# The turns of TensorE, ScalarE and VectorE in a four-sequence LM tower, re-ordered with the first sequence's attention ahead

**Trace summary.** How to read it: one execution, slowest core, us unless ns; L and a number is a source line. 1 busy time by engine, 2 the same in 40 slices (tenths; PEclk the granted TensorE clock), 3 DMA queues, 4 the chain that set the end, 5 groups by cost and what they waited for, 6 DMA issues and landing times.

```text
span 361.4 us, 10141 instructions
## 1 busy us (share of the span) xinstructions
PE 337.2 (93%) x3411; PEld 265.3 (73%) x3411; DVE 274.5 (76%) x903; ACT 211.9 (59%) x496; POOL 117.1 (32%) x127
## 2 busy tenths in 40 slices
PE   2999879899999999999999999969997999999996
PEld 2778757477535997449975478735887899999996
DVE  1778789789998993887998978799965674434476
ACT  1249585784767946183465337572327776786772
POOL 7873210032101000500140053425741177776500
PEclk9999989999999999999999999998999999999999
DMA  4599999600000000000000085100113113441072
GB/s 125 150 377 382 328 289 291 184 1 2 0 2 1 3 5 2 0 3 0 4 2 3 0 290 209 34 0 30 57 49 75 47 54 105 123 116 53 22 259 87
DMA packets 25032, 33.98 MB, mean 94 GB/s; under 512 B 4674, under 2 KB 19786, under 8 KB 24600
## 3 DMA queue, kind: packets, MB, share of 16 engines
q1 hardware_dynamic: 22200, 27.52, 25.0%
q0 software_dynamic: 2784, 5.84, 5.0%
HBM read 19.14 MB, written 14.40 MB: 93 GB/s over the span
## 4 chain that ended last, share of the span: by engine, by line
PE 74%; issue 7%; ACT 4%; POOL 4%; SPq 4%; DVE 4%; DMA 2%; DVEq 0%; POOLq 0%; ACTq 0%
PE bank L1116 9%; PE bank L1105 8%; PE bank L970 6%; PE bank L911 4%; PE bank L931 4%; PE bank L924 4%; PE bank L964 3%; POOL dealt L766 3%; PE bank L1136 3%; PE bank L952 3%; PE bank L1063 2%; PE bank L834 2%; PE bank L1128 2%; PE bank L852 2%; PE bank L985 2%
## 5 line engine op out<-in xcount | busy, mean ns | idle before, releaser
L1369 ACT ACTIVATE ht<-bank,arena 128x128 f32<-128x128 f32 x156 | 43.9, 374 | 16.2 <-PE bank L1105 15.6
L766 POOL DMA_INDIRECT dealt<-xy,arena x32 | 31.3, 977 | 31.0 <-DVE arena L1860 13.7
L1116 PE MATMUL bank<-big,ht 128*128 x312 | 40.1, 276 | 0.1
L1116 PEld LDWEIGHTS bank<-big,ht 128*128 128x128 f32 x312 | 37.3, 192 | 0.4 <-issue 0.3
L739 POOL TENSOR_TENSOR xn_d<-xn_d,wide 128x512 f32<-128x512 f32 x4 | 5.1, 1276 | 81.6 <-DVE wide L1581 81.6
L970 PE MATMUL bank<-xT_f,wq 128*128 128x512 f32 x64 | 31.0, 622 | 0.0
L774 POOL DMA_INDIRECT experts_out<-arena x27 | 27.1, 1003 | 9.1 <-issue 6.4
L1296 ACT ACTIVATE la<-bank,arena 128x512 f32<-128x512 f32 x16 | 10.9, 686 | 22.4 <-PE bank L964 22.3
L970 PEld LDWEIGHTS bank<-xT_f,wq 128*128 128x128 f32 x64 | 12.5, 202 | 13.7 <-issue 13.3
L1637 DVE TENSOR_TENSOR_SCAN lb<-la 128x512 f32<-128x512 f32 x16 | 19.5, 1219 | 2.5 <-ACT la L1301 2.4
L1136 PEld LDWEIGHTS bank<-ident 128*128 128x128 f32 x150 | 19.6, 204 | 2.0 <-issue 1.4
(11 more groups left out here) (316 smaller groups left out, 883.7 us busy)
## 6 DMA issues: line engine op xcount, KB each, us to landing
dealt<-w1s SPq DMA_DIRECT2D x3, 1768.5 KB, 17.5
big<-in_tv SPq DMA_DIRECT2D x2, 2048.0 KB
big<-in_ew SPq DMA_DIRECT2D x16, 256.0 KB, 5.3
dealt<-w1s SPq DMA_DIRECT2D x2, 1572.0 KB, 22.7
arena<-dealt SPq DMA_DIRECT2D x27, 65.5 KB, 1.9
wq<-in_wq SPq DMA_DIRECT2D x1, 1024.0 KB, 16.5
vv<-experts_out SPq DMA_DIRECT2D x2, 512.0 KB, 5.3
out<-h SPq DMA_DIRECT2D x3, 256.0 KB, 2.2
```

The source lines that it names most:

```text
L766: pool.indirect_dma_start(xs, bass.IndirectOffsetOnAxis(ap=goal[b][:, k, t:t + 1], axis=0), xy[b % 2][:, k, t, :], None).then_inc(s_deal[b ...
L1116: last = pe.matmul(p[:, 0:D], hid[n % DEEP][:, c * P:(c + 1) * P], big[:, bass.ds(e * FF + (E * FF + c * D), D)], start=(c == 0), stop=(c ...
L1369: last = act.activation(hid[n % DEEP][:, c * P:(c + 1) * P], of("K.up", n)[:, c * P:(c + 1) * P], ACT.Gelu, bias=eb1[:].rearrange("p e c - ...
```

**Starting point.**

| | before |
|---|---|
| median of 3 runs | 365.29 us (364.04 to 365.98) |
| profiled execution, its span | 361.4 us |
| PE busy | 337.2 us (93%), 3411 matmuls |
| PE busy from 82 to 200 us | 117.8 of 118 us |
| PE busy from 285 to 340 us | 54.9 of 55 us |
| DVE busy | 274.5 us (76%) |
| ACT busy | 211.9 us (59%) |
| POOL busy | 117.1 us (32%) |
| fills (L1136) on PE | 20.1 us, 150 matmuls |

**Reference program.**

```python
h = tok(x)                                  # three tables gathered and mixed by a softmax gate
h = h + attn0(layernorm(h))                 # linear attention with tanh, sin and cos features, 8 heads
h = h + ffn0(layernorm(h))                  # weights merged per sequence by a gate over 8 task vectors
h = h + attn1(layernorm(h))                 # gated causal linear attention, 8 heads of 64
h = h + moe(layernorm(h))                   # top 2 of 8 experts, GELU, 128 -> 512 -> 128
```

**Change tried.** The strings for `pe`, `act` and `dve` in `ORDER` list the same turns in another succession; no operation is added or taken out, and the bank of each PSUM group follows from the new order of `pe`. The lines that matter most of each string:

```diff
     "pe": (
-        "N0.0 N1.0 N2.0 T0.3 T0.5 N3.0 T0.7 A0.2 N4.0 N5.0 T1.3 N6.0 N7.0 T1.5 N8.0 T1.7 N9.0 N10.0 A1.2 N11.0 N12.0 "
-        "N13.0 N14.0 N15.0 N16.0 C0.0 N17.0 T2.3 C0.2 T2.5 N18.0 O0.2 N19.0 T2.7 N20.0 O0.4 N21.0 N22.0 C1.0 A2.2 D0.3 "
-        "H0.0 H0.2 C1.2 H0.4 H0.6 E0.0 E0.1 O1.2 E0.3 T3.3 C2.0 T3.5 C2.2 T3.7 F0.3 O1.4 F0.7 F0.15 F0.5 F0.23 F0.31 "
...
-        "G9.5 I1.5 F3.3 G8.8 G10.5 F3.7 F3.15 G10.4 G11.4 G9.8 F3.23 G10.8 G11.8 F3.31 F3.13 R1.1 F3.21 I2.3 I2.5 F3.29 "
-        "F3.37 F3.5 G12.2 R2.1 G12.0 G13.2 G13.0 G12.5 G14.2 G12.4 G13.4 G14.0 G15.0 G12.8 G13.5 G13.8 G14.5 G14.4 G15.4 "
...
-        "K32.1 K33.1 K31.3 K34.1 K32.3 K35.1 J0.1 J1.1 K36.1 K33.3 K37.1 K34.3 K35.3 K36.3 J2.1 K38.1 J3.1 K37.3 J4.1 "
-        "K38.3 J5.1 J6.1 J7.1"),
+        "N0.0 T0.3 T0.5 N1.0 T0.7 A0.2 N2.0 N3.0 N4.0 N5.0 T1.3 N6.0 N7.0 T1.5 N8.0 N9.0 T1.7 N10.0 A1.2 N11.0 N12.0 C0.0 "
+        "T2.3 N13.0 C0.2 T2.5 O0.2 T2.7 N14.0 N15.0 N16.0 O0.4 N17.0 N18.0 N19.0 A2.2 N20.0 N21.0 C1.0 D0.3 H0.0 N22.0 "
+        "H0.2 C1.2 H0.4 H0.6 E0.0 E0.1 O1.2 E0.3 T3.3 C2.0 T3.5 O1.4 N23.0 T3.7 F0.3 C2.2 F0.7 F0.15 F0.23 F0.31 D1.3 "
...
+        "G9.4 G10.4 F3.3 G11.0 G10.5 R1.1 F3.7 F3.15 G11.4 G9.8 F3.23 G10.8 G11.8 F3.31 F3.13 F3.21 I2.3 I2.5 F3.29 F3.37 "
+        "R2.1 F3.5 G12.2 G12.0 G13.2 G12.5 G14.2 G12.4 G13.0 G14.0 G15.0 G13.5 G12.8 G14.5 G13.4 G14.4 G15.4 G13.8 G14.8 "
...
+        "K31.3 K34.1 K35.1 K32.3 K36.1 K33.3 K34.3 J0.1 K35.3 K37.1 K38.1 K36.3 K37.3 K38.3 J1.1 J2.1 J3.1 J4.1 J5.1 J6.1 "
+        "J7.1"),
     "act": (
-        "T0.1 T0.4 T0.6 T1.1 A0.5 T0.8 B0.0 T1.4 B0.2 T1.6 B0.4 B0.6 T1.8 T2.1 A1.5 C0.1 B1.0 T2.4 B1.2 B1.4 T2.6 B1.6 "
-        "O0.3 O0.1 T2.8 D0.1 T3.1 A2.5 C1.1 D0.4 B2.0 H0.1 B2.2 B2.4 B2.6 E0.1 O1.3 E0.2 O1.1 E0.5 T3.4 C2.1 T3.6 F0.1 "
...
-        "K21.2 Q7.1 K22.2 I3.9 K23.2 K24.2 Q8.1 K25.2 K26.2 K27.2 Q9.1 K28.2 K29.2 Q10.1 K30.2 K31.2 K32.2 K33.2 K34.2 "
-        "K35.2 K36.2 Y0.0 K37.2 Y1.0 Y2.0 K38.2 Y3.0"),
+        "T0.1 T0.4 T0.6 A0.5 T1.1 T0.8 B0.0 B0.2 T1.4 B0.4 T1.6 B0.6 A1.5 T1.8 T2.1 C0.1 T2.4 B1.0 B1.2 T2.6 B1.4 O0.3 "
+        "O0.1 B1.6 T2.8 D0.1 A2.5 C1.1 D0.4 B2.0 H0.1 T3.1 B2.2 B2.4 B2.6 E0.1 E0.2 O1.3 O1.1 T3.4 E0.5 T3.6 F0.1 C2.1 "
...
+        "K21.2 K22.2 Q7.1 Q8.1 K23.2 K24.2 K25.2 K26.2 K27.2 K28.2 Q9.1 Q10.1 K29.2 K30.2 K31.2 K32.2 K33.2 K34.2 K35.2 "
+        "K36.2 Y0.0 Y1.0 K37.2 K38.2 Y2.0 I3.9 Y3.0"),
     "dve": (
-        "T0.0 T0.2 T1.0 A0.0 T1.2 A0.4 B0.1 B0.3 B0.5 A1.0 T2.0 B0.7 T2.2 A1.4 C0.1 B1.1 B1.3 B1.5 C0.3 T3.0 O0.0 B1.7 "
-        "A2.0 O0.5 D0.0 D0.2 A2.4 C1.1 B2.1 H0.3 B2.3 B2.5 H0.5 C1.3 O1.0 H0.7 B2.7 T3.2 E0.4 E0.6 C2.1 F0.0 F0.2 A3.0 "
...
-        "I1.3 F3.0 G10.1 F3.2 I1.6 G11.1 I1.8 F3.9 R1.0 G8.9 F3.17 F3.11 G9.9 F3.19 F3.25 G10.9 G11.9 I2.0 F3.33 F3.27 "
-        "I2.2 I2.3 F3.35 F3.14 R1.2 I2.6 F3.22 F3.30 I2.8 F3.38 R2.0 F3.6 R2.2 G12.1 G13.1 Z0.0 G14.1 G15.1 K0.0 G12.9 "
...
-        "K34.0 K35.0 K31.4 J2.0 J3.0 K36.0 K32.4 K37.0 K38.0 J4.0 J5.0 K33.4 Y0.1 K34.4 Y1.1 K35.4 Y2.1 K36.4 J6.0 J7.0 "
-        "K37.4 K38.4 Y3.1 J0.2"),
+        "T0.0 T0.2 T1.0 A0.0 A0.4 T1.2 B0.1 B0.3 B0.5 T2.0 A1.0 B0.7 T2.2 A1.4 C0.1 B1.1 C0.3 B1.3 O0.0 B1.5 T3.0 O0.5 "
+        "A2.0 B1.7 D0.0 D0.2 A2.4 C1.1 B2.1 H0.3 B2.3 B2.5 H0.5 C1.3 H0.7 O1.0 T3.2 B2.7 E0.4 E0.6 F0.0 C2.1 F0.2 O1.5 "
...
+        "F3.0 G10.1 G8.9 I1.6 F3.2 I1.8 R1.0 G11.1 R1.2 F3.9 F3.17 F3.11 G9.9 F3.19 G10.9 G11.9 F3.25 I2.0 F3.27 F3.33 "
+        "I2.2 I2.3 F3.14 F3.22 I2.6 F3.35 I2.8 F3.30 R2.0 F3.38 R2.2 F3.6 G12.1 Z0.0 G13.1 G14.1 G15.1 K0.0 K1.0 K2.0 "
...
+        "K31.4 J1.0 K36.0 K37.0 K38.0 K32.4 K33.4 Y0.1 K34.4 J2.0 J3.0 J4.0 K35.4 Y1.1 Y2.1 J5.0 J6.0 K36.4 J7.0 K37.4 "
+        "K38.4 Y3.1 J0.2"),
```

**Predicted.** TensorE was taken to bound the kernel, so only its idle places could give: 2.5 us at the front and 2.5 us at the routing, 365.3 - 2.5 - 2.5 = 360.3 us, between 354.5 and 366.5.

**After the run.** Run time went up by 3.6%.

The kernel takes 378.43 us after the change (median of 6 runs, 375.42 to 380.02) against 365.13 us for the kernel before (6 runs, 362.72 to 366.12): a ratio of 1.036, with a 95% interval of 1.0307 to 1.0413. It is slower by 13.3 us, and outside the predicted range. The profiled execution, the only one of the six with a trace, took 375.8 us, its span is 373.8 us; four of the others took 378.11 to 380.02 us.

The account below looks back on a forecast made before the run.

Parts of the forecast that it names:

- the sum: Whole kernel: 365.3 us less 2.5 us at the front and 2.5 us at the routing gives 360.3 us.
- both places: The front and the wait before the first expert tile; TensorE full behind them, so nearly all the gain is kept.
- its two gains: 2.5 us from sequence 0's earlier attention transpose and copy; 2.5 us from the load before the first expert tile.
- The three idle places that it named: TensorE idle 3.4 us from 41 to 50 us, 2.7 us from 240 to 255, 3.2 us from 270 to 285.
- The front: VectorE normalises sequence 0 before sequence 1's features; sequence 0's attention transpose and copy come 3 to 4 us sooner, 2.5 us gain.
- Sequence 1 is pushed back in exchange: At the front, sequence 1's work comes later and the fills only move; hence 2.5 us counted as gain.
- The routing: Earlier target rows start sequence 1's scatter sooner; load before first expert tile in time, 2.5 of 3.2 us idle gained.
- The rival: Batched turns put small new waits on TensorE in the middle and ScalarE's scalings land late: 368 us; chance of slower 0.20.

**Why the prediction was wrong.**

**The main cause.** The kernel became 13.3 us slower mostly in its last part, from the last attention chunks through the expert tiles to the end: putting the old order back there, in all three strings, took it from 378.43 to 368.91 us, 9.5 of the 13.3 us, part of it through the clock (6.5 us against the one run of the change whose mean granted clock was like those of that kernel). The largest single piece that a run took away is a PSUM bank that TensorE runs out of among the expert tiles: the turn that reads tile 6's result stands behind four weight copies instead of one, while TensorE's new order gives that tile's bank to the next transpose of gathered rows. TensorE waited 2.69 us there and its next matmuls ran at up to twice their time. Moving this one turn ahead of the copies took the kernel from 378.43 to 373.6 us, 4.8 us. More than half of that goes with the clock: the mean granted clock of whole runs was 0.982 in four of the six after the change and 0.991 in all four with the turn moved, and against the one run of the change at 0.991 (375.42 us) the gain is 1.8 us.

**The step that failed** is the sum, 365.3 - 2.5 - 2.5 us, "nearly all of it kept, as TensorE is full behind both places": it priced the full stretches at nothing, and neither of its two gains reached the end. The prediction read that TensorE was busy 54.9 of 55 us from 285 to 340 us as a stretch that could give nothing and lose nothing. It could lose: that stretch was full because each bank had been read out when it was wanted, and the change re-ordered that very stretch. From 300 to 310 us TensorE had 7.09 of 10 us after the change, 10.00 before. The sum had no term for it. To find it blind one would have gone along the new strings and asked, for each group of TensorE, which turn frees its bank and what now stands ahead of that turn; three more copies, 0.77 us apart in the trace, are a delay of some 2.3 us (an estimate), and the wait measured 2.69. (The three idle places that it named weren't quite the largest, as 5.8 us of the first 8 are idle too; nothing hangs on that.)

**The front: the step happened, the gain didn't.** The prediction counted 2.5 us for the transpose of sequence 0's attention and the copy behind it coming 3 to 4 us sooner. The copy came 3.6 us sooner. But VectorE then owed sequence 1's features, for which TensorE waited 1.19 us, and the transpose of the next stage ended at 63.7 us instead of 62.9. "Sequence 1 is pushed back in exchange" was said and given no price; in the trace it took the whole gain.

**The routing: right wait, wrong reason.** The prediction took 2.5 us for a scatter that starts earlier because its target rows are computed sooner. They were computed sooner, at 236.5 us instead of 246.1, but the scatter started at 246.41 us, before at 246.37, since on GpSimd, whose order is unchanged, a step of sequence 2's routing stands ahead of it and ended at 246.2; sequence 2's scatter started 3.0 us later. The 1.59 us wait before the first expert tile is gone because TensorE came there 5.9 us later than before. It wasn't a gain: the load was there in time because TensorE was late.

**The rival was nearer.** It named batches, small new waits in the middle and ScalarE's scalings ahead of the last GELU tiles, at 368 us; the kernel ended 10.4 us above even that. The middle is real: GpSimd's four adds, three of them ready long before, ran beside VectorE's operations in SBUF and made three of them more than three times as long (1.50 and 1.31 us for 0.42 and 0.43); issuing the adds in the order in which they are ready took 2.3 us off (376.12 us), 1.9 us with the last part put back (367.06 us, from 368.91). The tail is real too, and its size in the change is open: the one traced execution waits only 0.36 us there, but with nothing moved except GpSimd's adds a traced execution waited 2.38 us and ran at the low clock behind it, and with tile 6's read moved as well ScalarE's second scaling put behind the GELU took 1.1 us off (371.24 to 370.11 us). The batch shown to cost most was in the expert tiles, which the rival didn't name.

**What stays open.** With the last part as before and GpSimd's adds in the order in which they are ready the kernel is still some 2.4 us above the one before. The traces show candidates there, the front's 0.8 us and a longer stretch at the low clock while the second routing runs (a mean granted clock of 0.78 from 240 to 255 us against 0.89), but no run took one of them away. Nor were the 4.7 us split that the last part costs beside tile 6's turn, of which the tail may be a good part: the four executions of the change that took 378.11 to 380.02 us have no trace, and their mean clock of 0.982 is that of the traced execution, with only GpSimd's adds moved, that has the long wait in the tail. Not all of the low clock at the second routing hangs on the order: up to there the kernel with the last part put back and the one with tile 6's read moved have the change's order, and it was 0.89 in the trace of the one and 0.78 in that of the other.

**What to carry to other kernels.**

When banks go round in a ring, the reads that free them are on the critical path even where their engine has time to spare: in a new order, look for each such read at what now stands ahead of it, and move it before copies and bookkeeping. A stretch in which the bound engine is full has nothing to give but can lose, and a sum over removed waits needs a term for the full stretches that the change re-orders. A wait that disappears is a gain only if its releaser came earlier; if the waiting engine came later, nothing was won.

**What the runs showed of the hardware.**

- VectorE and GpSimd held each other up, but only in some operations. Beside GpSimd's adds, which read and write SBUF, a tensor_scalar on 128x512 float32 in SBUF took 1.50 us instead of 0.42, and the scan 1.69 instead of 1.22; a tensor_tensor with an operand in PSUM took 0.68 us with and without them. GpSimd's add of 1.27 us took up to 2.18. In the kernel before one such tensor_scalar began 0.14 us ahead of an add and took 0.47 us, the add 1.45. The Trainium skill, page "SBUF — State Buffer", section "SBUF: two separate sides", says that VectorE, in operations with two inputs in SBUF or in its two-port modes, and GpSimd share one pair of ports as "an exclusive lock, not a bandwidth split": whichever starts first has the pair for its whole instruction. The trace agrees: the one that began first nearly kept its time (0.47 us against 0.43), and the tensor_scalar that began during an add took 1.08 us more, less than the add's own 1.39 to 1.46 us, as if it had waited for the rest of it.
- After the wait of 2.69 us TensorE's granted clock fell to its lower level, 1.2 of 2.4 GHz, for part of the next 4 us, and the next eight matmuls took 2.07 us instead of 1.06; without the wait they took 1.15 at a clock of 1.00. The wait cost 1.6 us beyond its own length in the two groups that followed it. How much of an execution ran at the low clock varied: six runs of the kernel after the change had mean granted clocks of 0.982 to 0.991, and took 380.02 to 375.42 us.
